# Projection prologue reordered, and the first head pair's keys, queries and values copied inside SBUF

### What is the reference?

```python
mod = (silu(c) @ wmod).reshape(4, 6, 1, 1024)
sa, ca, ga, sb, cb, gb = (mod[:, i] for i in range(6))
h = layernorm(x) * (1 + ca) + sa
xw = einsum('bhtd,hde->bhte', heads(h), w_att_val)          # queries
att = softmax(einsum('bhte,bhse->bhts', xw, heads(h)) / 8)  # keys are h itself
vx = h @ wv_w.T + wv_b                                      # values
x = x + ga * ((att @ heads(vx)) @ out_w.T + out_b)
h = layernorm(x) * (1 + cb) + sb
x = x + gb * ffn(h)                                         # ternary weights, 8-bit activations
```

### What was edited?

Three things change. In the order of the prologue, the 9 weight tiles are loaded ahead of the second token block, ScalarE and VectorE split them earlier, among the modulation columns, and TensorE starts value tile 0 and query tile 0 of block 0 before the statistics of block 1 and the key norms of block 0. In the loop over blocks, VectorE forms the diagonals of block b + 2 in block b after value and query tile 2, and no more after tile 3. For the first head pair, `kg`, `qg` and `vg` are allocated in the first program block (where `wm`, `wv` and others share their memory for a while) and filled by DMAs from SBUF to SBUF, which GpSimd issues behind each store; the loads of that pair from device memory are dropped, the attention stage waits on the stores' and copies' semaphores, and SyncE, instead of GpSimd, waits for the end of all stores, at the start of the attention block.

```diff
+        home = (nc.sbuf_base + 31) // 32 * 32
+        sb("home_fence", [128, 40960 + 32], mybir.dt.uint8)
+        def at(name, shape, dtype, offset):
+            return nc.alloc_sbuf_tensor_at(name, shape, dtype, offset=offset)
+        kg0 = [at(f"kg{p}_0", [128, S], BF16, home + 8192 * p) for p in range(2)]
+        qg0 = [at(f"qg{p}_0", [128, TQ], BF16, home + 16384 + 4096 * p) for p in range(2)]
+        vg0 = [at(f"vg{p}_0", [128, KC * 128], BF16, home + 24576 + 8192 * p) for p in range(2)]
+        h_stored = [Sig(nc, f"h_stored{i}") for i in range(2)]
+        q_stored = [Sig(nc, f"q_stored{i}") for i in range(2)]
+        v_stored = [Sig(nc, f"v_stored{i}") for i in range(2)]
+        q_copied = Sig(nc, "q_copied")
...
             selof = sb("selof", [64, 128], st=p1)
-            wm = [sb(f"wm{i}", [128, E], st=p1) for i in range(4)]
-            mjunk = sb("mjunk", [128, E], st=p1)
+            wm = [at(f"wm{i}", [128, E], F32, home + 4096 * i) for i in range(4)]
+            mjunk = at("mjunk", [128, E], F32, home + 16384)
...
             hsq = sb("hsq", [128, NCH * 512], BF16, st=p1)
-            wv32 = [sb(f"wv32_{i}", [128, E], st=p1) for i in range(2)]
-            wavp = [sb(f"wavp{p}", [128, E], BF16, st=p1) for p in range(2)]
+            wv32 = [at(f"wv32_{i}", [128, E], F32, home + 20480 + 4096 * i) for i in range(2)]
+            wavp = [at(f"wavp{p}", [128, E], BF16, home + 24576 + 6144 + 8192 * p) for p in range(2)]
...
             vo = [[sb(f"vo{p}_{i}", [128, E], BF16, st=p1) for i in range(2)] for p in range(2)]
-            qo = [[sb(f"qo{p}_{i}", [128, 1024], BF16, st=p1) for i in range(2)] for p in range(2)]
+            qo = [[at(f"qo{p}_0", [128, 1024], BF16, home + 6144 + 8192 * p),
+                   sb(f"qo{p}_1", [128, 1024], BF16, st=p1)] for p in range(2)]
...
                     load_xb(0)
-                    load_wv(0)
-                    load_wv(1)
-                    load_xn(1)
-                    load_xb(1)
+                    for k in range(9):
+                        load_wv(k)
                     wvb_in.up(sp.dma_start(out=wvb_bc[:], in_=d_wvb.to_broadcast([128, E])), 16)
-                    for k in range(2, 9):
-                        load_wv(k)
-                    for b in range(2, NBL):
+                    for b in range(1, NBL):
...
                     def store_h(b):
+                        if b == 6:
+                            pool.wait_ge(q_stored[0].sem, 64 * NBQ)
+                            pool.wait_ge(q_copied.sem, 32 * NBQ)
...
                                 in_=hp[pl][b % 2][:].rearrange("p (c t) -> p c t", t=512)), 16)
+                            h_stored[b % 2].up(pool.dma_start(
+                                out=kg0[pl][:, b * 512:(b + 1) * 512],
+                                in_=hp[pl][b % 2][:, 0:512]), 16)
...
                                 in_=qo[pl][k % 2][:].rearrange("p (c t) -> p c t", t=512)), 16)
+                            if j == 0:
+                                q_copied.up(pool.dma_start(
+                                    out=qg0[pl][:, b * 512:(b + 1) * 512],
+                                    in_=qo[pl][0][:, 0:512]), 16)
...
                                                        in_=vo[pl][k % 2][:]), 16)
+                            v_stored[k % 2].up(pool.dma_start(
+                                out=vg0[pl][:, k * 128:(k + 1) * 128],
+                                in_=vo[pl][k % 2][:, 0:128]), 16)
...
                                 store_q(blk, j)
-                    for i in range(2):
-                        pool.wait_ge(h_stored[i].sem, 16 * NBL)
-                        pool.wait_ge(q_stored[i].sem, 16 * 4 * NBQ)
-                        pool.wait_ge(v_stored[i].sem, 16 * 4 * NBL)
...
                         for pi, (lp, rp) in enumerate(SPLIT3):
+                            if n == 0 and rp == 1:
+                                pe.wait_ge(wvlo_ready.sem, 9)
...
                     for blk in range(NBL):
-                        if blk + 1 < NBL:
+                        if 1 <= blk and blk + 1 < NBL:
                             broadcast_stats(blk + 1)
-                        key_norms(blk)
+                        if blk >= 1:
+                            key_norms(blk)
...
                         if blk == 0:
-                            pe.wait_ge(wvlo_ready.sem, 9)
+                            pe.wait_ge(wvhi_ready.sem, 9)
...
                                 queries(blk, j)
+                            if blk == 0 and j == 0:
+                                broadcast_stats(1)
+                                key_norms(0)
...
                             act.wait_ge(q_stored[k % 2].sem, 32 * (k // 2))
+                        if j == 2:
+                            act.wait_ge(q_copied.sem, 32 * (b + 1))
...
                     std(0)
-                    weight_hi(0)
-                    weight_hi(1)
+                    for k in range(6):
+                        weight_hi(k)
...
                     high(0)
+                    for k in range(6, 9):
+                        weight_hi(k)
                     h_squares(0)
-                    weight_hi(2)
                     squares(1)
-                    for k in range(3, 9):
-                        weight_hi(k)
...
                     for blk in range(NBL):
+                        if blk == 0:
+                            query(0, 0)
...
                             modulate(blk + 1)
-                        if blk < NBQ:
+                        if 1 <= blk < NBQ:
...
                         if k >= 2:
-                            dve.wait_ge(v_stored[k % 2].sem, 32 * (k // 2))
+                            dve.wait_ge(v_stored[k % 2].sem, 64 * (k // 2))
...
                             dve.wait_ge(q_stored[k % 2].sem, 32 * (k // 2))
+                        if j == 2:
+                            dve.wait_ge(q_copied.sem, 32 * (b + 1))
...
                     diagonals(0)
-                    for j in range(4, 16):
+                    for j in range(4, 8):
...
                     weight_lo(0)
+                    weight_lo(1)
                     normalise(0)
+                    for j in range(8, 16):
+                        mod_column(j)
+                        if j % 2 == 1:
+                            weight_lo(j // 2 - 2)
...
                     ca1_ready.up(dve.tensor_single_scalar(ca1c[:], modc[:, 8:16], 1.0, op=AL.add))
-                    weight_lo(1)
                     low(0)
-                    weight_lo(2)
+                    for k in range(6, 9):
+                        weight_lo(k)
                     sums(1)
-                    for k in range(3, 9):
-                        weight_lo(k)
...
                     for blk in range(NBL):
+                        if blk == 0:
+                            value(0, 0)
+                            query(0, 0)
...
                                 nmax[:].rearrange("p (g j h) -> p g h j", g=2, j=4), axis=AX.X))
-                        for j in range(4):
+                        for j in range(1 if blk == 0 else 0, 4):
...
                                 variance(blk + 2)
-                        if blk + 2 < NBL:
-                            diagonals(blk + 2)
+                                diagonals(blk + 2)
...
         with contextlib.ExitStack() as p4:
-            kg = [[at(f"kg{p}_0", [128, S], BF16, home + 8192 * p),
-                   sb(f"kg{p}_1", [128, S], BF16, st=p4)] for p in range(2)]
-            qg = [[at(f"qg{p}_0", [128, TQ], BF16, home + 16384 + 4096 * p),
-                   sb(f"qg{p}_1", [128, TQ], BF16, st=p4)] for p in range(2)]
-            vg = [[at(f"vg{p}_0", [128, KC * 128], BF16, home + 24576 + 8192 * p),
-                   sb(f"vg{p}_1", [128, KC * 128], BF16, st=p4)] for p in range(2)]
+            kg = [[kg0[p], sb(f"kg{p}_1", [128, S], BF16, st=p4)] for p in range(2)]
+            qg = [[qg0[p], sb(f"qg{p}_1", [128, TQ], BF16, st=p4)] for p in range(2)]
+            vg = [[vg0[p], sb(f"vg{p}_1", [128, KC * 128], BF16, st=p4)] for p in range(2)]
...
                             out=d_o[1][rows, thq * 512:(thq + 1) * 512], in_=oglo[:]), 16)
-                    for pair in range(8):
+                    for i in range(2):
+                        sp.wait_ge(h_stored[i].sem, 64 * NBL // 2)
+                        sp.wait_ge(q_stored[i].sem, 64 * NBQ)
+                        sp.wait_ge(v_stored[i].sem, 128 * NBL)
+                    for pair in range(1, 8):
...
                                 in_=d_v[pl][:, rows].rearrange("(k p) c -> p k c", p=128)), 16)
-                        if pair >= 1:
-                            for b in range(4 * pair - 5 if pair >= 2 else 0, 4 * pair - 1):
-                                store_block(b)
+                        for b in range(4 * pair - 5 if pair >= 2 else 0, 4 * pair - 1):
+                            store_block(b)
...
                         t2 = pair % 2
```

(16 more changed lines are left out.)

### What does the profiler show before the change?

How to read it: one execution, slowest core, us unless ns; L and a number is a source line. 1 busy time by engine, 2 the same in 40 slices (tenths; PEclk the granted TensorE clock), 3 DMA queues, 4 the chain that set the end, 5 groups by cost and what they waited for, 6 DMA issues and landing times. The chain is left out here.

```text
span 3457.1 us, 63388 instructions; the slowest of 8 cores (3409.3 to 3457.1 us)
## 1 busy us (share of the span) xinstructions
PE 3125.3 (90%) x23108; PEld 1250.3 (36%) x23108; DVE 2373.8 (69%) x2648; ACT 1673.3 (48%) x1873; POOL 274.0 (8%) x491
## 2 busy tenths in 40 slices
PE   0589896799489999999999999999989799999998
PEld 0244443233123333333333333333334344444444
DVE  4665652579378888888988888889857554444444
ACT  1444230678376666666666666666635422222221
POOL 1112111122110000000000000001000000000000
PEclk7799878899799999999999999999999899999999
DMA  7555513967862411313213113112154300000000
GB/s 233 174 174 174 168 67 104 258 190 227 129 204 56 114 42 48 108 46 95 61 50 106 42 53 103 53 62 79 43 169 141 108 27 25 25 25 25 25 25 25
DMA packets 182076, 335.64 MB, mean 97 GB/s; under 512 B 78048, under 2 KB 108192, under 8 KB 179728
## 3 DMA queue, kind: packets, MB, share of 16 engines
q0 software_dynamic: 55632, 195.54, 18.5%
q1 hardware_dynamic: 123840, 127.65, 13.4%
q10 hardware_dynamic: 2304, 8.39, 0.6%
HBM read 251.82 MB, written 79.71 MB: 96 GB/s over the span
## 5 line engine op out<-in xcount | busy, mean ns | idle before, releaser
L1029 DVE SCALAR_TENSOR_TENSOR plo<-p 128x1024 bf16<-128x1024 f32 x1024 | 1201.0, 1220 | 331.6 <-ACT p L916 328.0
L916 ACT ACTIVATE p<-s_ps,negCp 128x1024 f32<-128x1024 f32 x1024 | 1090.0, 1112 | 524.6 <-PE s_ps L828 524.2
L828 PE MATMUL s_ps<-qg,kg 64*128 64x512 bf16 x6144 | 767.5, 382 | 122.7 <-ACT p L916 73.4
L848 PE MATMUL o_ps<-p,vg 128*64 128x512 bf16 x4096 | 647.5, 395 | 0.0
L828 PEld LDWEIGHTS s_ps<-qg,kg 64*128 64x128 bf16 x6144 | 258.8, 94 | 619.1 <-issue 389.9
L848 PE MATMUL o_ps<-plo,vg 128*64 128x512 bf16 x2048 | 391.2, 379 | 12.8 <-DVE plo L1029 11.8
L1431 PE MATMUL g_ps<-wg,kq2T 128*128 128x512 fp8e4 x1024 | 389.3, 380 | 1.6 <-PEq L1173 1.6
L1433 PE MATMUL u_ps<-wu,kq2T 128*128 128x512 fp8e4 x1024 | 389.1, 380 | 0.0
L345 PE MATMUL ring<-wvp,hp 128*128 128x512 bf16 x1536 | 364.3, 402 | 2.9 <-DVE v L565 2.9
L860 PE MATMUL sum_ps<-p,onesb 128*32 128x512 bf16 x2048 | 330.0, 400 | 0.0
L860 PE MATMUL sum_ps<-plo,onesb 128*32 128x512 bf16 x2048 | 313.9, 385 | 0.0
(11 more groups left out here) (173 smaller groups left out, 2492.5 us busy)
## 6 DMA issues: line engine op xcount, KB each, us to landing
xn<-xs SPq DMA_DIRECT2D x32, 512.0 KB, 8.0
xb<-xT SPq DMA_DIRECT2D x8, 2048.0 KB, 19.2
d_h<-hp POOLq DMA_DIRECT2D x16, 1024.0 KB, 5.5
d_v<-vo POOLq DMA_DIRECT2D x64, 256.0 KB, 2.4
kg<-d_h SPq DMA_DIRECT2D x16, 1024.0 KB, 10.5
abuf<-wgT POOLq DMA_DIRECT2D x32, 512.0 KB, 6.7
dbuf<-wmodT POOLq DMA_DIRECT2D x32, 512.0 KB, 6.0
vg<-d_v SPq DMA_DIRECT2D x16, 1024.0 KB, 22.0
```

The costliest lines, as they stand in the source:

```text
L828: mm = pe.matmul(s_ps[it % 2][:, hh * 512:(hh + 1) * 512], kg[lp][t2][base:base + 64, kc * 128:(kc + 1) * 128], qg[rp][t2][base:base + 64, ...
L848: pe.matmul(o_ps[b % 2][64 * hh:64 * hh + 64, :], vg[lp][t2][:, vcol:vcol + 64], rt[:, hh * 512:(hh + 1) * 512], start=(pi == 0 and kc == ...
L916: p_ready.up(act.activation(p32[it % NP][:], s_ps[it % 2][:], AF.Exp, bias=negCp[:, pair:pair + 1], scale=0.125))
L1029: plo_ready.up(dve.scalar_tensor_tensor(plo[it % NP][:], p32[it % NP][:], CENTRE, phi[it % NP], op0=AL.mult, op1=AL.subtract))
```

### How long did it take before?

| what | us |
|---|---|
| time, median of 3 runs (3445.88 to 3842.6) | 3459.62 |
| the profiled execution's own time | 3458.7 |
| its span, slowest core (others from 3409.3) | 3457.1 |
| PE busy (TensorE matmul) | 3125.3 (90%) |
| DVE busy (VectorE) | 2373.8 (69%) |
| ACT busy (ScalarE) | 1673.3 (48%) |
| PE idle ahead of `broadcast_stats`, 8 times (L304) | 152.2 |
| of that, the longest | 85.4 |
| PE idle ahead of the first scores (L828), once | 46.9 |

### What was predicted before the run?

TensorE was taken to set the pace in the projection stage and at its end, standing still in three places. Terms of -34, -35, -10, -38 and +9 us sum to -108, so 3352 us, range 3325 to 3400.

### Faster or slower?

The edit saved 3.0% of the run time.

The changed kernel takes 3353.26 us (median) against 3459.62 us: a ratio of 0.9702, 95% interval 0.9665 to 0.9739, by this ratio about 103 us less. The span of its profiled execution is 3351.4 us on the slowest core, 3332.0 us on the fastest. In some executions, of kernels with pauses and without, cores run at a mean clock down to 0.81 and the whole takes up to 12% longer; the ratios leave these out.

A forecast was written before the change was run, and what follows sets the result against it.

The forecast's parts named there:

- The pauses ahead of the statistics' broadcast: Projection stage, block starts: TensorE's 5.78 us wait for the diagonals, counted six times, goes when they move earlier; minus 35 us.
- The clock behind the pauses: Projection stage: a stretch with a pause ran at clock 0.77, one without at 0.98; 10 us more taken off.
- The earlier start: Prologue: first value tile begins at about 90 us instead of 125.15, with weights split earlier and block two loaded later; minus 34.
- The handover: Projection to attention: TensorE's 46.91 us wait for the first pair's planes falls to about 8 us through the copies; minus 38.
- the give-back: Attention's opening meets the second pair's loads and first weight pieces with nothing fetched ahead, and slow value-plane issue stays; plus 9 us.
- The danger named: Value tiles: buffers freed only after late small-row copies, 5 us in each of 32, add 160 us; about 3510; slower 0.03.

### Why was the prediction right, and where its terms were not?

The main cause of the gain is that TensorE no longer stands still for the diagonals at the block starts. Moved alone into the kernel before, they gave 3387.2 us (ratio 0.9795), about 71 of the 103 us; put back alone into the changed kernel, they cost nearly the same (ratio 0.9911 instead of 0.9702, 2.1%). The standstill costs twice: by its own length, about 32 us here, and by the lower clock that TensorE is granted behind it, 25 to 40 us.

The forecast of 3352 us met the measured 3353.3 us, and faster was the right verdict, but it was the sum that was right. Term by term:

- The pauses ahead of the statistics' broadcast, six of 5.78 us, forecast at 35 us: right. With the pauses filled by matmuls that nothing reads, and the diagonals as late as before, the kernel took 3382.9 us (ratio 0.9794). So the waiting itself is worth 0.9794 - 0.9702 = 0.92%, 32 us, and the projection stage says the same, 426.8 - 394.2 = 32.6 us on the mean core.
- The clock behind the pauses, forecast at 10 us: the term that was mis-sized. From open to filled pauses the ratio goes from 0.9911 to 0.9794, 1.17% or 40 us, and the projection stage from 466.9 to 426.8 us on the mean core of the profiled executions. Averaged over the executions that enter the ratios, the mean core's span lay 33.9 us below the kernel before with open pauses and 58.5 us below with filled ones, 25 us apart; so the price is 25 to 40 us. The step that failed was to price the clock from one stretch with a pause (0.77) beside one without (0.98), and to take only a small part of the difference. Three stretches of 36, 40 and 36 us in the kernel before, in which TensorE was never idle, read 0.81 each; one of such stretches would have shown that the pause was not slowing just its own neighbourhood.
- Where the clock was lost: these long stretches at 0.81 fell on cores 4 and 5 of the kernel before, and the slowest core sets the time: the projection stage took 73 us more there than with the diagonals moved alone (454.4 against 381.2 us), of which 33 us are the waiting and 40 us the clock, but only 48 us more on the other six cores, with about 15 us for the clock, near the forecast. In the changed kernel, without the pauses, the clock reads 1.00 from 200 to 480 us on every core. The Trainium skill, TensorE: Matmul & The Clock Gate, section Seeing it yourself, states a third clock of 13/16 (81.2%) beside the two levels, which a peak-current limit sets for a whole die once three of its cores run dense matmuls. The value agrees with the 0.81 here. The condition does not agree in the profiled executions: the changed kernel runs these matmuls on all eight cores at 1.00, and in the kernel before, from 376 to 406 us, cores 4 and 5 read 0.81 and the other two of their die 1.00.
- The earlier start, forecast at 34 us: the first tile came 31.5 us earlier on the slowest core, but nearly half of that is no gain. With the old order of the prologue put back alone, the start was 30.5 us later and the projection stage 13.0 us shorter on the mean core, and the kernel took 3368.0 us (its interval overlaps that of the changed kernel, so this rests on the stretches). What the prediction left out is what the second block's later data cost: VectorE now has to normalise block 1 between value tiles 0 and 1 and to form its low plane ahead of reading value tile 2, and TensorE waits 3.46 and 3.41 us for its buffers and runs 48 matmuls in 12.21 us instead of 10.52 behind each wait.
- The handover, forecast at 38 us less and 9 us given back: the wait fell by 34.8 us (46.91 to 12.13), and the rest of the kernel grew by 17.2 us on the slowest core. With the copies taken out, the mean core's handover was 32.2 us longer and the rest 16.1 us shorter. The mechanism was as forecast, the give-back came out at nearly twice its size: ScalarE did 24 exponentials in attention's first 60 us instead of 32, and waited 19.1 us for weight pieces instead of 7.1. With the second pair's loads held until 32 key chunks were done it did 32 again, but 29 instead of 35 in the next 60 us, and the kernel took 3356.1 us.
- The danger named, that buffers come free too late because of the copies, did not appear: with and without copies the projection stage lasts 394.2 and 394.0 us.

The terms that were too large, start and handover, and the one that was too small, the clock, cancel, and that they do so is luck. On the slowest core of the two profiles the stretches give -31.5 - 56.7 - 34.8 + 17.2 = -105.8 us. Sorted by cause, with the 13.0 us of block 0 counted to the start and the clock as what remains, this is about -18 for the start (forecast -34), -33 for the waits (-35), -37 for the clock (-10) and -18 for the handover with its give-back (-29).

### What carries over to other kernels?

Here a short, regular standstill of TensorE cost more than its length on the slowest core. Look at the granted clock of the stretches between the pauses that are fully busy, on every core, and price them at that clock, not only at the idle time. Where data cannot come earlier, work of no use in the pause bought back 1.17% here; issuing the producer one tile earlier bought all. A wait removed at a stage's end has to be set against what the next stage got done, by prefetch, in that time, and an earlier first tile against when the second block's data arrive.

### What did the runs show of the hardware that was not expected?

- Between the levels of 1.2 and 2.4 GHz the records show stretches at 0.81 of full clock, with TensorE fully busy: 36, 40 and 36 us in the kernel before on core 5, and 172 to 224 us behind the pause at 162.89 us with the diagonals put back. Cut into windows of 1 us, the stretch from 376 to 412 us reads 0.81 in each of them; an alternation of the two levels would have to be faster than that, and whether it is one the windows don't show. In the projection stages profiled it came only with pauses: in each kernel with the pauses filled or removed, the cores' projection stages lay within 5 us of each other.
- It began at different times on different pairs of cores; the two cores of a pair work on the same batch element. Before, the projection stage took 455.3 and 453.4 us on cores 4 and 5 and 425.8 to 431.4 on the other six. With the diagonals put back it took 454.8 and 453.8 us on cores 0 and 1, 467.0 and 467.6 on 2 and 3, 484.5 and 486.5 on 4 and 5, 459.8 and 460.9 on 6 and 7; from 484 to 520 us all eight cores read 0.81. Which pair was the slowest changed from execution to execution: of ten with the diagonals put back it was 4 and 5 in four, 0 and 1 in three, 2 and 3 in two, 6 and 7 in one. So neither the data nor the place of the core fixes it; why pairs stays open.
- In the profiled executions the pauses seem to cost more with the earlier start: 466.9 - 394.2 = 72.7 us of projection on the mean core, against 435.8 - 381.2 = 54.6 in the kernel before. Averaged over the executions that enter the ratios, the difference shrinks to nearly nothing: putting the diagonals back lengthened the mean core's span from 3344.1 to 3405.7 us, 61.6 us, and moving them alone shortened it from 3433.5 to 3375.6 us, 57.9 us.
